# Channel norm with one-pass variance, packed statistics and shared work on GpSimd

**Profile.** One profiled execution on the slowest core, in us unless ns is written; L12 is line 12 of the kernel. 1 busy time (PEld: TensorE's weight loads), 2 busy tenths in 40 slices (PEclk: granted clock), 3 DMA queues, 4 the chain that ended last, 5 costly groups with the idle time before them and its releaser, 6 DMA issues.

```text
span 338.2 us, 9123 instructions; the slowest of 8 cores (329.9 to 338.2 us)
## 1 busy us (share of the span) xinstructions
PE 291.5 (86%) x4010; PEld 214.8 (63%) x4010; DVE 165.0 (49%) x293; ACT 176.6 (52%) x323; POOL 23.8 (7%) x39
## 2 busy tenths in 40 slices
PE   1989879877649988789999997998899999988993
PEld 1957657656638877655558663586866677644682
DVE  1954412312005667624338358975723268255944
ACT  1475444212225976555569475453755676515641
POOL 4000001113000140000000003000040000000000
PEclk9998888888667888868888999999799999999998
DMA  7999999996999289904532235693205440400006
GB/s 194 308 335 334 338 333 328 308 280 104 271 253 302 65 167 188 270 14 102 128 92 51 61 88 109 123 143 144 109 18 139 112 110 2 104 23 2 0 8 243
DMA packets 27671, 53.32 MB, mean 158 GB/s; under 512 B 3334, under 2 KB 17896, under 8 KB 24552
## 3 DMA queue, kind: packets, MB, share of 16 engines
q1 hardware_dynamic: 26800, 52.19, 57.0%
q10 hardware_dynamic: 576, 0.30, 0.4%
q0 software_dynamic: 256, 0.26, 0.3%
HBM read 32.42 MB, written 5.24 MB: 111 GB/s over the span
## 4 chain that ended last, share of the span: by engine, by line
PE 67%; DMA 13%; ACT 9%; DVE 5%; issue 3%; SPq 1%; POOL 0%; ACTq 0%; DVEq 0%; POOLq 0%
PE bank L792 28%; DMA Wm<-in_mix_w 9%; PE bank L782 7%; PE bank L749 6%; PE bank L691 5%; PE bank L853 4%; PE bank L895 3%; PE bank L956 3%; PE bank L704 2%; PE bank L879 2%; ACT xk L1154 2%; PE bank L732 2%; DMA xt<-in_x_by_row 2%; DMA Y<-spectra 1%; PE bank L865 1%
## 5 line engine op out<-in xcount | busy, mean ns | idle before, releaser
L792 PE MATMUL bank<-xk,T 128*64 128x256 f32 x768 | 102.6, 421 | 2.3 <-ACT xk L1154 1.7
L792 PEld LDWEIGHTS bank<-xk,T 128*64 128x64 f32 x768 | 63.5, 142 | 41.2 <-issue 10.8
L1190 ACT ACTIVATE qks<-bank 64x512 f32<-64x512 f32 x64 | 37.9, 592 | 36.3 <-PE bank L792 36.0
L1460 DVE TENSOR_TENSOR qks<-qks 128x512 f32<-128x512 f32 x32 | 20.5, 688 | 47.5 <-DMA qks<-qks 47.4
L782 PE MATMUL bank<-w,xs 96*128 96x48 f16 x1088 | 34.3, 187 | 4.6 <-issue 2.0
L782 PEld LDWEIGHTS bank<-w,xs 96*128 96x128 f16 x1088 | 31.9, 98 | 9.3 <-issue 5.5
L1154 ACT ACTIVATE xk<-bank 128x480 f32<-128x480 f32 x60 | 32.1, 572 | 9.3 <-PE bank L782 8.3
L1452 DVE COPY xk<-bank 128x480 f32<-128x480 f32 (+1 forms) x52 | 30.1, 623 | 13.4 <-PE bank L782 12.8
L976 PE MATMUL bank<-Wm,bd 128*32 128x128 f32 x512 | 19.7, 307 | 5.4 <-DMA Wm<-in_mix_w 3.0
L1395 DVE SCALAR_TENSOR_TENSOR x<-bank,x 128x512 f32<-128x512 f32 x16 | 11.1, 692 | 27.0 <-PE bank L749 27.0
L691 PE MATMUL bank<-fh_sb,xt 128*128 128x128 f32 x128 | 17.6, 308 | 7.2 <-DMA xt<-in_x_by_row 7.2
(11 more groups left out here) (113 smaller groups left out, 358.1 us busy)
## 6 DMA issues: line engine op xcount, KB each, us to landing
Wm<-in_mix_w SPq DMA_DIRECT2D x16, 1024.0 KB, 29.5
xt<-in_x_by_row SPq DMA_DIRECT2D x8, 512.0 KB, 10.9
x<-in_x SPq DMA_DIRECT2D x4, 1024.0 KB, 16.2
qks<-qks SPq DMA_DIRECT2D x64, 64.0 KB, 2.0
qks<-qks SPq DMA_DIRECT2D x32, 128.0 KB, 2.3
out_y<-x SPq DMA_DIRECT2D x8, 512.0 KB, 2.7
xs<-xh SPq DMA_DIRECT2D x12, 272.0 KB, 6.7
basis<-in_basis SPq DMA_DIRECT2D x4, 784.0 KB
```

The costliest lines, as they stand in the source:

```text
L792: last = nc.tensor.matmul(bank[to][64 * e:64 * e + 64, i * NP:(i + 1) * NP], T[:, g * GC + ch, t, :], xk[:, ch, :, t:t + PB].rearrange("p ...
L1190: last = nc.scalar.activation(dst[e][u % RING][64 * e:64 * e + 64], bank[4 + ty][64 * e:64 * e + 64, :], ACT.Copy)
L1460: last = nc.vector.tensor_tensor(KS[e][u % RING], QQ[e][u % RING], KS[e][u % RING], ALU.mult)
```

**Old kernel.**

| what | value |
|---|---|
| median of three runs | 339.45 us |
| the profiled execution's own time | 340.03 us |
| its span (slowest core; cores 329.9 to 338.2) | 338.2 us |
| PE busy | 291.5 us, 86% |
| ACT busy | 176.6 us, 52% |
| DVE busy | 165.0 us, 49% |
| POOL busy | 23.8 us, 7% |
| chain that ended last, by engine | PE 67%, DMA 13%, ACT 9%, DVE 5% |
| chain that ended last, L792 (depthwise filters) | 28% |

**Computes.**

```python
x = x + L0(_gn(x))       # Fourier layer: rfft2, mix 32x32 modes, irfft2
x = x + L1(_gn(x))
# L1, on (b, 32, 128, 128):
q = depthwise3x3(conv1x1(x)); k, v = depthwise7x7(conv1x1(x))
out = ifft2(fft2(patch8x8(q)) * fft2(patch8x8(k))).real
mu = out.mean(axis=1, keepdims=True)                 # over the 32 channels
var = ((out - mu) ** 2).mean(axis=1, keepdims=True)
out = (out - mu) / sqrt(var + 1e-05) * ln_w + ln_b   # the channel norm
out = conv1x1(out * v) + proj_b
```

**Modification.** The variance becomes the mean of the squares less the square of the mean. ScalarE writes the squares of each uncentred unit from PSUM right after copying the unit out; VectorE keeps a second running sum, of the squares, for units 0 to 6, and adds up one unit fewer than before in the first; TensorE adds the last unit in while it folds. The statistics stand in one 128x128 tile rather than in 128x256, and a matmul spreads the reciprocal root back. GpSimd centres channels 12 to 15 and scales channels 8 to 11. The order of the v filters and their PSUM banks change, the low part of the next image's input (`dve_xl`) is made after the gates, and half of the loads of its high part are issued before those of the low part. The semaphore declarations are left out of the diff here.

```diff
@@ -82,7 +82,8 @@
 T_BANK = (1, 2, 3, 7)
 PW_BANK = (2, 3, 1, 0)
 PW_NEXT_BANK = (6, 4, 2, 3)
-V_BANK = (1, 2, 3, 4, 5, 6, 0, 7)
+V_BANK = (1, 2, 3, 4, 5, 0, 7, 6)
+SUM_BANK, STAT_BANK, RSTD_BANK = 5, 6, (6, 7)
 TURN_OUT_BANK = (6, 4)
 PJ_BANK = (1, 0, 7, 5, 2, 3)
...
@@ -343,13 +344,16 @@
         both_tmp = sb(ctx, "both_tmp", [P, 2 * BANK])
         tmp = [both_tmp[:, i * BANK:(i + 1) * BANK] for i in range(2)]
         turned = [tmp[0], tmp[1], qks[:, 5], qks[:, 6]]
-        deviation = [both_tmp[:, :], qks[:, 5:7].rearrange("p a n -> p (a n)")]
         acc = tmp[0]
-        chsum = tmp[0][:, 0:NP]
+        sqacc = tmp[1]
+
+        mu_sb, stat = tmp[0][:, 0:NP], [tmp[0][:, NP + NP // 2 * k:NP + NP // 2 * (k + 1)] for k in range(2)]
+        packed = tmp[1][:, NP:NP + NP // 2]
         rstd = tmp[1][:, 0:NP]
 
         squared = [[qks[:, k] for k in range(2)], [tmp[k][:, :] for k in range(2)]]
         Y = sb(ctx, "Y", [P, KX, C])
+        o_sq = [Y[:, KX // 2 * k:KX // 2 * (k + 1), :].rearrange("p k c -> p (k c)") for k in range(2)]
         bst = sb(ctx, "bst", [P, 2, 8])
         gst = sb(ctx, "gst", [P, 12])
         eps_sb = sb(ctx, "eps_sb", [P, 1])
...
@@ -497,6 +504,10 @@
             for hl in range(first):
                 load(0, xh, XH_SPLIT, TILES, hl)
                 load(2, xh, 0, TILES, hl)
+            if d:
+                for hl in range(first, HL):
+                    for s in (0, 2):
+                        load(s, xh, 0, TILES, hl)
             sp.wait_ge(xl_made, b + d + 1)
             if b + d > 0:
                 sp.wait_ge(xl_made_pool, b + d)
@@ -504,7 +515,7 @@
             for hl in range(first):
                 load(1, xl, 0, TILES, hl)
             for hl in range(first, HL):
-                for s, src in ((0, xh), (2, xh), (1, xl)):
+                for s, src in ((1, xl),) if d else ((0, xh), (2, xh), (1, xl)):
                     load(s, src, 0, TILES, hl)
 
...
@@ -613,12 +624,22 @@
         def pool_xl(pool, i):
 
 
-            pool.wait_ge(mu_filled, i)
             pool.wait_ge(normal, 2 * i + 2)
             pool.wait_ge(xh_made, 2 * i + 2)
             for (dst, src), (hi, _) in list(zip(x_split(xl, i), x_split(xh, i)))[3:]:
                 last = nc.gpsimd.tensor_tensor(dst, src, hi, ALU.subtract)
             last.then_inc(xl_made_pool, 1)
+
+        def pool_layernorm(pool, b):
+
+
+            pool.wait_ge(mu_copied, b + 1)
+            o = o_sb[:, :, 12:16, :]
+            nc.gpsimd.tensor_tensor(o, o, over_channels(mu_sb), ALU.subtract).then_inc(cen_pool, 1)
+            pool.wait_ge(rstd_copied, b + 1)
+            pool.wait_ge(cen, b * 3 + 3)
+            o = o_sb[:, :, 8:12, :]
+            nc.gpsimd.tensor_tensor(o, o, over_channels(rstd), ALU.mult).then_inc(normed_pool, 1)
 
         def pool_residual(pool, n):
 
@@ -662,8 +683,10 @@
             pool_residual(pool, 1)
             pool_gn(pool, 2)
             pool_pads(pool, 2)
+            pool_layernorm(pool, 0)
             pool_xl(pool, 1)
             pool_residual(pool, 2)
+            pool_layernorm(pool, B - 1)
 
         def pe_sums(i):
 
...
@@ -823,12 +846,12 @@
                 pe.wait_ge(toep_in, 16)
             if V_BANK[u] in (4, 5):
                 pe.wait_ge(qk_out, b * 16 + 16)
-            elif V_BANK[u] == 6:
-                pe.wait_ge(o_out, b * 8 + 7)
+                if V_BANK[u] == SUM_BANK:
+                    pe.wait_ge(mean_packed, b + 1)
             elif V_BANK[u] == 0:
-                pe.wait_ge(cen, b * 4 + 4)
-            elif V_BANK[u] == 7:
-                pe.wait_ge(ln_rstd, b + 1)
+                pe.wait_ge(mu_copied, b + 1)
+            elif V_BANK[u] in RSTD_BANK:
+                pe.wait_ge(rstd_copied, b + 1)
             for i in channels:
                 last = pe_filter(V_BANK[u], [(1, 4 * CI[1] + e * C16 + 2 * u + i) for e in range(2)], i)
             if 1 in channels:
@@ -849,22 +872,66 @@
                     pe.wait_ge(gn_chain, GN_LINKS + 2)
             else:
                 pe.wait_ge(o_out, b * 8 + u - 1)
+                pe.wait_ge(sq_made, b * 8 + u - 1)
             for e in range(2):
                 last = nc.tensor.matmul(bank[6 + u % 2][64 * e:64 * e + 64, :], inv_sb[:, PP * e:PP * e + PP],
                                         KS[e][u % RING], start=True, stop=True)
             last.then_inc(inv_filled, 1)
 
-        def pe_var(b, k):
+        def pe_stats(b):
 
 
             pe = nc.tensor
-            pe.wait_ge(sq_made, b * 4 + k + 1)
+            last_o = [o_sb[:, :, C16 - 2 + c, :] for c in range(2)]
+            last_sq = [by_half(o_sq[1])[:, c] for c in range(2)]
+
+            def means(sources, start, stop):
+                for n, src in enumerate(sources):
+                    last = nc.tensor.matmul(bank[0][:, NP:2 * NP], fold_sb[:, :], src,
+                                            start=(start and n == 0), stop=(stop and n == 1))
+                return last
+
+            def packed_sums(to, at, sources, start, stop):
+                for n, src in enumerate(sources):
+                    for h in range(2):
+                        last = nc.tensor.matmul(bank[to][64 * h:64 * h + 64, at:at + NP // 2], pair_sb[:, :],
+                                                src[h], start=(start and n == 0), stop=(stop and n == 1))
+                return last
+
+            def halves_of(a):
+
+                return [a[:, 0:NP // 2], a[:, NP // 2:NP]]
+
+            def by_quarter(a):
+
+                return [a[:, 0:SW // 2], a[:, SW // 2:SW]]
+
+            pe.wait_ge(summed, b * 6 + 6)
+            means([acc[:, 0:NP], acc[:, NP:2 * NP]], True, False)
+            pe.wait_ge(qk_out, b * 16 + 16)
+            packed_sums(SUM_BANK, 0, [halves_of(acc[:, 0:NP]), halves_of(acc[:, NP:2 * NP])], True, False)
+            pe.wait_ge(sq_summed, b * 6 + 6)
+            pe.wait_ge(o_out, b * 8 + 7)
+            pe.wait_ge(sq_made, b * 8 + 7)
+            packed_sums(STAT_BANK, 0, [halves_of(sqacc[:, 0:NP]), halves_of(sqacc[:, NP:2 * NP])], True, False)
+            pe.wait_ge(o_out, b * 8 + 8)
+            means(last_o, False, True).then_inc(mu_filled, 1)
+            packed_sums(SUM_BANK, 0, [by_quarter(o) for o in last_o], False, True)
+            pe.wait_ge(sq_made, b * 8 + 8)
+            packed_sums(STAT_BANK, 0, [by_quarter(o) for o in last_sq], False, True).then_inc(stats_filled, 1)
+
+        def pe_spread(b):
+
+
+            pe = nc.tensor
+            pe.wait_ge(ln_rstd, b + 1)
+            pe.wait_ge(var_diff, b + 1)
+            pe.wait_ge(sq_made, b * 8 + 8)
             for h in range(2):
-                for e in range(2):
-                    at = h * BANK + e * NP
-                    last = nc.tensor.matmul(bank[7][64 * e:64 * e + 64, 0:NP], pair_sb[:, :],
-                                            deviation[k % 2][:, at:at + NP], start=(k + h == 0), stop=(k + h == 4))
-            last.then_inc(sq_used, 1)
+                last = nc.tensor.matmul(bank[RSTD_BANK[h]][:, NP:NP + NP // 2],
+                                        fold_sb[64 * h:64 * h + 64, :], packed[64 * h:64 * h + 64, :],
+                                        start=True, stop=True)
+            last.then_inc(rstd_filled, 1)
 
         def pe_turn(b, n):
 
...
@@ -923,18 +990,11 @@
             pe_v(b, 2, (0,))
             pe_inv(b, 7)
             pe_v(b, 2, (1,))
-            pe.wait_ge(summed, b * 7 + 7)
-            for e in range(2):
-                last = nc.tensor.matmul(bank[0][:, NP:2 * NP], fold_sb[:, :], acc[:, e * NP:(e + 1) * NP],
-                                        start=(e == 0), stop=(e == 1))
-            last.then_inc(mu_filled, 1)
-            pe_v(b, 3, (0,))
-            for k in range(4):
-                pe_var(b, k)
-            pe.wait_ge(var_copied, b + 1)
-            nc.tensor.matmul(bank[7][:, NP:2 * NP], fold_sb[:, :], chsum, start=True, stop=True).then_inc(var_filled, 1)
-            pe_v(b, 3, (1,))
-            for u in range(4, UNITS):
+            pe_stats(b)
+            pe_v(b, 3)
+            pe_v(b, 4)
+            pe_spread(b)
+            for u in range(5, UNITS):
                 pe_v(b, u)
             pe.wait_ge(gated, b * 8 + 1)
             pe_warm(WARM["turn"], V_BANK[0])
...
@@ -1160,13 +1220,20 @@
             act.wait_ge(inv_filled, b * 8 + u + 1)
             nc.scalar.activation(o_sb[:, :, 2 * u:2 * u + 2, :].rearrange("p s c n -> p c s n"),
                                  by_half(bank[6 + u % 2][:, :]), ACT.Copy).then_inc(o_out, 1)
+            if u >= 2:
+                act.wait_ge(sq_summed, b * 6 + max(u - 2, 1))
+            elif due(b):
+                act.wait_ge(stats_filled, b)
+            nc.scalar.activation(o_sq[u % 2], bank[6 + u % 2][:, :], ACT.Square).then_inc(sq_made, 1)
 
         def act_affine(act, b, u):
 
             if u == 0:
                 act.wait_ge(ln_scaled, 2)
-            if u % 2 == 0:
```

(82 more changed lines are left out.)

**Estimate beforehand.** VectorE and TensorE, ending together before the transposes, were taken to bound each image's norm. Gaining 2.2 us and losing 1.3 per image, 2 x (2.2 - 1.3), about 1.8 us less, gave 337.7 us, 8 in 10 between 334.5 and 340.6.

**Outcome.** New time over old: 1.0245, so slower.

The kernel became slower: 345.82 us median over four runs (344.73 to 346.81), against 338.18 us for the kernel before, run beside it (336.75 to 339.79). The ratio is 1.0245, with a 95% interval of 1.0194 to 1.0296, some 8 us. That it is slower is clear; whether by more than 2% the interval leaves open. The time lies above the range of the prediction.

A forecast was written before the change was run, and what follows sets the result against it.

The forecast's parts named there:

- both VectorE and TensorE had to gain before the transposes could start: Second image, last inverse transform to first transpose: VectorE's last gate and TensorE's warming matmuls end together at 323.47 us.
- the shorter chain of statistics: Between last inverse transform and first transpose: TensorE's warming ends near 320.7 us, VectorE norms at about 311.6, not 313.2.
- moving one centring and one norm to GpSimd: In the second image's norm: with one norm moved to GpSimd, VectorE ends near 321.3 us rather than 323.47.
- The sum: Over both images: 2.2 us gained less 1.3 lost in each, about 1.8 us less in all.
- ScalarE's third square waits for VectorE's first sum of squares: In the unit loop: the 1x1 convolution's copies start about 1.3 us late and TensorE waits, lost in each image.
- the low part of the next image's input, now made after the gates, might land late: At the next image's 1x1 convolution: with GpSimd also slower, 2 us more in each, about 341.5 us.
- a tail with a small chance: Late low part and slower GpSimd pieces, about 341.5 us; slower by over 1% had chance 0.11.
- The other half of that tail: In the norm: GpSimd takes longer than reckoned for its two pieces; with the late low part, about 341.5 us.

**Why the prediction was wrong.**

The main cause of the outcome is that here GpSimd and VectorE didn't work side by side on data in SBUF, and the change puts GpSimd's centring and scaling exactly beside such work of VectorE. With those two pieces given back to VectorE, which adds two 1.2 us passes to it in each image (and with GpSimd's part of the next image's low input held back until VectorE's norms are done), the kernel took 337.93 us, a ratio of 1.000 (0.9963 to 1.0037) to the kernel before, where the change measured 1.0245 (1.0194 to 1.0296). In the traces the norms of the two images, each from the last inverse transform to the first transpose, take 41.8 us together without GpSimd and 48.4 with it.

The kernel before took 46.7 us for the same two stretches. So, set against the kernel before, the conflict turned a gain of 4.9 us into a loss of 1.7. Nearly all the rest of the 6.1 us by which the slowest core's trace grew is the late low part of the next image's input (2.1) and the second image's own 1x1 convolution (2.5).

How the 6.6 us come about can be read in the second image. GpSimd centres from 312.85 to 315.22 us; VectorE issues a 128x128 `tensor_scalar` at 313.24 that needs 0.23 us, and it ends at 315.30. Later VectorE's first norm and GpSimd's scaling start together at 318.44 and 318.52: the norm takes its 1.22 us, the scaling 3.38 instead of 2.37, and the next norm, at 319.58, ends only at 322.98, 1.08 us after GpSimd. One waits for the other to the end, in both directions; both lengths, 2.06 and 3.38 us, are the same within 0.01 us on all eight cores. The two long operations of VectorE cost 1.8 and 2.2 us, the two pieces taken off it save 2.4, and that leaves 1.6 of the 1.9 us by which this norm is longer than without GpSimd. In the first image GpSimd then made its part of the low input, 3.70 us instead of 2.53, and four scalings of VectorE (each with two operands in SBUF) took 3.71 us instead of 1.67. TensorE sat idle for 3.32 us before the warming matmuls; its granted clock, 1.00 in the stretch with that idle time, was 0.68 in the stretch of the warming matmuls, which took 5.47 us instead of 3.84. Of the two levels, 1.2 and 2.4 GHz, 1.00 is the upper. The lower clock is not the main thing: on four cores of two other traces (with the low part not waited for, and with the first sum earlier), after the same idle time of 3.3 us, the warming took 3.84 us, and the norm was 24.9 us instead of 25.6. Without GpSimd in the norm that idle time is gone, the clock stays at 1.00 and the warming takes 3.84 us.

The Trainium skill, "SBUF — State Buffer", section "Who interferes with whom", describes this: VectorE and GpSimd share one pair of ports as an exclusive lock; a VectorE instruction with two inputs in SBUF needs it against a GpSimd instruction that reads SBUF, so do forms of `tensor_scalar` and copy that use two ports, and one with at most one input in SBUF outside these modes does not. The traces agree: the `tensor_scalar` from SBUF and the norms with two inputs there were held up, a 128x128 operation of VectorE with one operand in PSUM took its 0.29 us while GpSimd was centring, and gates that read PSUM kept their 1.28 us for two beside GpSimd's work.

Point by point:

- That both VectorE and TensorE had to gain before the transposes could start: right.
- That the shorter chain of statistics gains about 2.2 us in each image: right as a mechanism, and nearly in size, but only without GpSimd. From the last inverse transform to the transposes the kernel before took 23.35 and 23.34 us, and the change without GpSimd's pieces 20.90 in both, 2.4 less. That the size fits is partly luck: the 2.2 us counted on one norm less for VectorE, and the 2.4 came with that norm kept, since the statistics were ready sooner than reckoned. VectorE began to norm 10.6 us after the last inverse transform, with four centrings behind it, where the forecast had 11.4 with three and the kernel before took 13.0.
- That moving one centring and one norm to GpSimd brings VectorE's end forward to about 321.3 us: this step failed, and it is the one that made the forecast wrong. The forecast end is 21.1 us after the last inverse transform; measured were 24.8 us in the first image and 22.8 in the second. (The stated steps, the norms 1.6 us sooner and one of 1.2 us less, give 320.7 rather than 321.3; that is small beside the miss.) The sum took each operation of VectorE at its length from before, when GpSimd's one piece of work, 2.53 us, ran beside centrings that read their mean from PSUM, and so no row showed the two in conflict. With GpSimd the stretch took 25.61 and 22.81 us, so image 0 lost 2.3 us and image 1 gained 0.5. The forecast had the two stretches 4.4 us shorter and they came 1.7 longer: 6.1 of the 7.9 us by which the slowest core's trace missed the forecast. Most of what is left is the late low part (2.1), which the sum put at nothing.
- That ScalarE's third square waits for VectorE's first sum of squares, and starts the 1x1 convolution's copies 1.3 us late in both images: right as a mechanism, wrong in size and place. In the second image of the slowest core ScalarE waited 2.28 us, as the sum stood behind a product for whose data VectorE waited 5.22 us on a DMA, and the convolution took 2.5 us longer; in the first there was no wait, and it took 0.5 longer. Together that is 3.0 us against the forecast 2.6, so the total fits by luck. Over the eight cores the second image's convolution took 0.5 to 2.5 us longer. With the sum moved ahead of the product it took 0.5 longer on all eight, and the kernel took 343.29 us, a ratio of 1.0166 (1.0071 to 1.0261).
- That the low part of the next image's input, now made after the gates, might land late: this was named, but as a tail with a small chance. It was the rule: TensorE waited 2.48 us where it had waited 0.37, and 0.95 to 2.5 us on the other cores. The matmuls behind the wait ran slower too on seven of the eight cores, so that from the transposes to the next image's first inverse transform the change took 35.6 us in the median of the cores and the kernel before 31.9. With that wait alone taken away, by loading the high part in the low part's place, the stretch took 32.0 and the kernel 340.86 us, a ratio of 1.0074 (1.0018 to 1.0131).
- The other half of that tail, that GpSimd takes longer than reckoned, had the wrong form: its centring took 2.37 us, close to the 2.16 us for as many elements in the trace before. What grew was VectorE, and with it the one piece of GpSimd that had to wait for VectorE (3.38 us).

With all three costs taken away (GpSimd out of the norm, the low part not waited for, the first sum earlier) the kernel took 333.97 us, a ratio of 0.9873 (0.9829 to 0.9917). That run loads the high part in the low part's place for the second image, so it tells what the costs add up to and isn't a kernel to use. The one-pass statistics are worth having: they shorten the norm by 2.4 us in each image and cost 0.5 us in its convolution. What came with them cost more.

**What to carry to other kernels.**

Before work is moved from VectorE to GpSimd, look at where the operands of VectorE's operations in that stretch lie: with all of them in SBUF the two engines took turns here, and a long GpSimd operation held up even a 0.2 us link of VectorE's critical chain. Put GpSimd's work beside VectorE's operations that read PSUM, as the earlier order did by letting it go with the mean. And when a new operation waits for an engine that in turn waits for a DMA, take its start from the latest landing in the trace. Read a wait that depends on landings on all the cores: here the slowest core had one of the longest waits for the first sum, and the fastest filters behind the wait for the low part.

**What the runs showed of the hardware.**

- The wait between VectorE and GpSimd goes both ways and lasts to the end of the other's operation: 2.06 us for a 0.23 us `tensor_scalar`, 3.40 for a 1.22 us norm, and 3.38 for a GpSimd scaling of 128x1024 elements, where a centring of the same shape took 2.37. A `scalar_tensor_tensor` with two inputs in SBUF is held up as well: four took 3.71 us instead of 1.67.
- Waiting for the low part cost more than the wait. In the three traces with that wait (the change, without GpSimd in the norm, with the first sum earlier) TensorE took 13.1 to 14.3 us for the 96 filter matmuls behind the fills (from their start to the inverse transform that follows) on 21 of 24 cores, and 11.9 to 12.0 on three; in the three without it (the kernel before, where the low part is made early, the low part not awaited, all three edits) it took 11.9 on all 24. So on most cores the filters are slower because the late low part is awaited. The windows of the slowest core without GpSimd in the norm (start and end, length, busy us and instructions of TensorE, its weight loads, VectorE, ScalarE and GpSimd, granted clock, DMA share, GB/s):

```profile
209.50:216.70 7.20, 7.20 (x59) 3.93 (x55) 7.20 (x11) 4.11 (x10) 0.00 (x0) 1.00 0.55 83
216.70:222.00 5.30, 3.81 (x34) 3.62 (x33) 5.30 (x11) 2.45 (x5) 2.54 (x2) 1.00 0.00 0
237.50:244.30 6.80, 5.45 (x133) 5.22 (x129) 4.11 (x7) 4.58 (x9) 0.00 (x0) 0.50 0.03 10
244.30:258.70 14.40, 14.39 (x98) 8.27 (x100) 1.29 (x2) 5.91 (x10) 3.95 (x2) 0.81 0.29 69
```

In this run TensorE waited 0.78 us for the low part (239.15 to 239.93) and had been busy for 5.45 of the 6.80 us at a clock of 0.50, the lower of its two levels. Microsecond by microsecond, the clock was 1.00 until 236, 0.61 in the next, 0.50 from 237 to 249, and 1.00 again from 250. So it fell before that wait, behind the gaps of TensorE at 230 to 231 and 233 to 235 us. With all three edits it fell in the same fills, but was at 1.00 again (from 240) before the filters began at 243.39. The two differ in how long the clock stays low. One core with the wait (the change's slowest, 2.48 us) kept its 11.9 us all the same; why, the runs don't tell.
